# Part of an attention weight's inverse from ScalarE's Ln and Exp to VectorE's reciprocal, on eight cores

**Profiler page.** One profiled execution on the slowest core, in us unless ns is written; L12 is line 12 of the kernel. 1 busy time (PEld: TensorE's weight loads), 2 busy tenths in 40 slices (PEclk: granted clock), 3 DMA queues, 4 the chain that ended last, 5 costly groups with the idle time before them and its releaser, 6 DMA issues.

```text
span 5765.1 us, 86923 instructions; the slowest of 8 cores (5736.3 to 5765.1 us)
## 1 busy us (share of the span) xinstructions
PE 3658.7 (63%) x21056; PEld 1955.5 (34%) x21080; DVE 3042.6 (53%) x4118; ACT 2641.1 (46%) x2401; POOL 268.4 (5%) x241
## 2 busy tenths in 40 slices
PE   1699999887883455333333333324699999887881
PEld 1566666433331122001010000002566666433330
DVE  3233333464667445677777777755233333565666
ACT  2222222233333311899999999972222222333332
POOL 2000000000001133000000000002000000000003
PEclk9899999999996677555555555557899999999995
DMA  7666667799996322000000000016666666899996
GB/s 248 187 218 204 207 204 218 257 306 304 304 321 210 99 48 53 24 14 9 14 9 14 13 10 13 6 42 208 195 216 209 205 205 220 270 321 304 327 310 218
DMA packets 379447, 975.15 MB, mean 169 GB/s; under 512 B 115060, under 2 KB 155892, under 8 KB 313492
## 3 DMA queue, kind: packets, MB, share of 16 engines
q1 hardware_dynamic: 295236, 823.52, 45.7%
q10 hardware_dynamic: 73552, 112.49, 5.4%
q0 software_dynamic: 10240, 33.56, 1.7%
HBM read 806.27 MB, written 163.05 MB: 168 GB/s over the span
## 4 chain that ended last, share of the span: by engine, by line
PE 42%; DMA 17%; ACT 15%; issue 13%; DVE 10%; POOL 2%; SPq 1%; DVEq 0%; ACTq 0%; POOLq 0%
PE pp L500 35%; DMA ht<-h 8%; ACT tb L1040 8%; ACT zb L1040 6%; PE pp L515 4%; DVE zb L968 4%; DMA ys<-yo 3%; PE pp L604 1%; DMA y<-pool 1%; DMA xrow<-xs 1%; POOL xs L1215 1%; PE pp L583 1%; DMA xB<-pool 1%; DVE yac L833 1%; SPq L250 1%
## 5 line engine op out<-in xcount | busy, mean ns | idle before, releaser
L500 PE MATMUL pp<-wu,xT 128*128 x9984 | 1391.1, 270 | 101.8 <-issue 38.1
L500 PE MATMUL pp<-wq,ht 128*128 x4992 | 1154.3, 388 | 251.0 <-DMA ht<-h 113.6
L500 PEld LDWEIGHTS pp<-wu,xT 128*128 128x128 bf16 x9984 | 956.3, 96 | 517.8 <-issue 317.0
L1040 ACT ACTIVATE gel<-pp 128x512 bf16<-128x512 f32 (+1 forms) x640 | 375.0, 586 | 1308.1 <-PE pp L500 1175.9
L647 PE MATMUL pp<-eb,vp 128*65 128x512 bf16 (+3 forms) x640 | 261.1, 562 | 1000.8 <-ACT eb L1040 602.8
L818 DVE COPY hst<-pp 128x512 bf16<-128x512 bf16 (+1 forms) x640 | 265.1, 417 | 1169.9 <-PE pp L515 690.1
L1040 ACT ACTIVATE wq<-stg 128x2048 bf16<-128x2048 f32 x240 | 457.6, 1910 | 864.7 <-DMA stg<-wdn 690.3
L833 DVE TENSOR_TENSOR yac<-pp,yac 128x512 f32<-128x512 f32 x936 | 646.4, 691 | 380.9 <-PE pp L500 288.4
L500 PEld LDWEIGHTS pp<-wq,ht 128*128 128x128 bf16 x4992 | 493.6, 99 | 911.0 <-issue 498.2
L1040 ACT ACTIVATE zb<-zb 128x2048 f32<-128x2048 f32 (+1 forms) x320 | 524.6, 1640 | 0.1
L647 PEld LDWEIGHTS pp<-eb,vp 128*65 128x65 bf16 x640 | 87.4, 161 | 1179.5 <-issue 1170.5
(11 more groups left out here) (135 smaller groups left out, 2183.2 us busy)
## 6 DMA issues: line engine op xcount, KB each, us to landing
stg<-wup SPq DMA_DIRECT2D x256, 1024.0 KB, 6.4
stg<-wdn SPq DMA_DIRECT2D x256, 1024.0 KB, 11.1
ht<-h SPq DMA_DIRECT2D x288, 512.0 KB, 9.0
h<-hst ACTq DMA_DIRECT2D x288, 256.0 KB, 5.9
xrow<-xs SPq DMA_DIRECT2D x78, 256.0 KB, 3.7
ys<-yo ACTq DMA_DIRECT2D x156, 128.0 KB, 4.1
pool<-x SPq DMA_DIRECT2D x32, 512.0 KB, 3.9
ht<-h SPq DMA_DIRECT2D x32, 384.0 KB, 4.9
```

The costliest lines, as they stand in the source:

```text
L500: i = e.matmul(out, stationary[k], w_tiles[k][..., bass.ds(col, 256)], start=(k == 0), stop=(k == n - 1))
L1040: return e.activation(out=dst, in_=src, func=func, **kw)
```

**Starting point.**

| what | value |
|---|---|
| time, median of 3 runs | 5769.75 us (5756.3 to 5784.51) |
| the profiled execution's own time | 5766.66 us |
| its span (slowest core) | 5765.1 us |
| spans of the eight cores | 5736.3 to 5765.1 us |
| PE busy | 3658.7 us (63%) |
| DVE busy | 3042.6 us (53%) |
| ACT busy | 2641.1 us (46%) |
| POOL busy | 268.4 us (5%) |

**Reference program.**

```python
q0 = sqrt(kc + sum(q * q)); k0 = sqrt(kc + sum(k * k))
inner = einsum('bhld,bhsd->bhls', q, k) - q0[..., None] * k0[:, :, None, :]
arg = maximum(-inner / hyp_k, 1.0 + EPS)
dis = sqrt(hyp_k) * arccosh(arg)
attn_weight = 1.0 / (EPS + dis)
attn_weight = where(causal, attn_weight, -inf)
attn = softmax(attn_weight)
out = einsum('bhls,bhsd->bhld', attn, v)
```

**Change tried.** Of every batch the last columns (256 of a full one, 128 of a diagonal one) no longer take part in ScalarE's `at_l3` and `at_r` passes. VectorE computes them instead, in place, with a multiply-and-add and a reciprocal, after its sum of the batch that follows. ScalarE's last exponential waits for both.

```diff
+    def by_vector(widths):
+
+        return 256 if widths[3] == 512 else 128
...
+        def inverse(b):
+
+            h, Jq, jk0, widths = batch(b)
+            w = sum(widths)
+            d = ZB[b % 4][:, w - by_vector(widths):w]
+            e.wait_ge(S["at_l2"], b + 1)
+            own.done(e.tensor_scalar(out=d, in0=d, scalar1=CONSTS[:, 32 + h:33 + h],
+                                     scalar2=ATT_EPS, op0=ALU.mult, op1=ALU.add))
+            own.wait()
+            e.reciprocal(out=d, in_=d).then_inc(S["at_ri"], 1)
...
             if 1 <= b <= NBAT:
                 summed(b - 1)
+            if 2 <= b < NBAT + 2:
+                inverse(b - 2)
             if strip_ending(b - 4) is not None:
                 strip_out(strip_ending(b - 4))
...
                 z1 = ZB[(b - 1) % 4][:, 0:w1]
+                zs = ZB[(b - 1) % 4][:, 0:w1 - by_vector(batch(b - 1)[3])]
                 e.wait_ge(S["at_u"], b)
                 act(z1, z1, AF.Ln).then_inc(S["at_l2"], 1)
...
                 e.wait_ge(S["at_l2"], b)
-                act(z1, z1, AF.Ln, scale=CONSTS[:, 32 + h1:33 + h1],
+                act(zs, zs, AF.Ln, scale=CONSTS[:, 32 + h1:33 + h1],
                     bias=BIAS_ATTEPS).then_inc(S["at_l3"], 1)
             if b >= 2:
                 w2 = sum(batch(b - 2)[3])
                 e.wait_ge(S["at_r"], b - 1)
+                e.wait_ge(S["at_ri"], b - 1)
...
             if 1 <= b <= NBAT:
                 e.wait_ge(S["at_l3"], b)
-                act(z1, z1, AF.Exp, scale=-1.0).then_inc(S["at_r"], 1)
+                act(zs, zs, AF.Exp, scale=-1.0).then_inc(S["at_r"], 1)
```

More of the change, by code:

```diff
@@ L43 @@
     "qks0", "qks1", "qks2", "qt0", "qt1", "qt2",
-    "at_sc", "at_z", "at_sq", "at_l1", "at_u1", "at_u", "at_l2", "at_l3", "at_r",
+    "at_sc", "at_z", "at_sq", "at_l1", "at_u1", "at_u", "at_l2", "at_l3", "at_r", "at_ri",
     "at_E", "at_M", "at_av", "at_ev", "rs0", "rs1", "at_rc", "rd0", "rd1", "rb0", "rb1", "at_ot",
```

**Predicted.** ScalarE was taken to bound the attention stage: 54.6 us of removed columns, less a few microseconds lost at successive diagonal batches, with VectorE's 335 us fitting its idle time, gave a 48 us gain and 5722 us; range 5695 to 5775 us.

**Outcome.** Change in run time: -1.1%.

| | before | after |
|---|---|---|
| median of the runs timed together | 5766.8 us (5756.3 to 5784.51, 4 runs) | 5711.02 us (5688.11 to 5715.77, 4 runs) |
| profiled execution, its span | 5766.66 us, 5765.1 us | 5715.77 us, 5714.2 us |
| DVE busy | 3042.6 us | 3283.6 us |
| ACT busy | 2641.1 us | 2587.1 us |

The ratio of the times is 0.9892, with a 95% interval of 0.9856 to 0.9929: the kernel became faster by about 1%, 56 us between the medians. ScalarE is busy for 54.0 us less and VectorE for 241 us more.

A forecast was written before the change was run, and what follows sets the result against it.

The forecast's parts named there:

- ScalarE bounds the stage: Attention stage: ScalarE never waits; 65,536 columns fewer in its two passes, at 0.83 ns each, save 54.6 us in all.
- VectorE's price: New scaling and reciprocal on VectorE: about 2.5 us a full and 1.5 us a diagonal batch, 335 us in all.
- It fits in VectorE's idle time: Attention stage: some 315 us of new work against 410 us idle on VectorE, which ends just short of being the bound.
- Where the work was put doesn't hinder: Last exponential starts 7.3 us after the next batch's sum has ended; the new work takes 2.5 us of that.
- A few microseconds would be lost where diagonal batches follow one another: Successive diagonal batches, where VectorE is the longer: a few microseconds lost, leaving a gain of 48 us.
- The way to the other side: Reciprocal at 12 ns a column adds some 480 us to VectorE, about 5845 us; slower by over 0.5% given 0.11.
- 8.3 to 9.2 ns a column: VectorE's reciprocal at eight times its measured column, from the skill's repeat count: VectorE binds by a little, about 5735 us.

**Why the prediction was right.**

The measured cause of the 56 us: ScalarE, which bounds the attention stage and never waits in it, was relieved of 65,536 columns (32,768 in each of two passes), and the stage became 54.0 to 54.5 us shorter on all eight cores, while VectorE did the moved work in time in which it had been idle.

- **ScalarE bounds the stage, and 65,536 columns at 0.83 ns are worth 54.6 us.** Right. From the first to the last start of the final exponential it took 1509.8 us before and 1455.8 us after. With ScalarE's passes cut and nothing computed in their place, the stretch was 1455.7 us and the kernel 0.9908 of its old time. The stretch misses both passes of the first batch and one of the second, which are 0.4 us of the 54.6.
- **VectorE's price, 335 us for all batches.** The right size, 13% too high: the new instructions take 280.5 us, and VectorE waits 16.5 us between the scaling and the reciprocal (0.10 us each time, where 0.17 stood). The reciprocal took 1.753 us for 256 columns and 0.953 us for 128 where 1.9 and 1.0 had been drawn out from rows of 4 and 16 columns; the scaling 0.35 and 0.28 us where at most 0.43 and 0.29 stood. That the slope between the tiny rows came out as 6.9 ns a column, near the measured 6.25, is in part luck. The 4-column reciprocal took 160 to 178 ns before the change, but 119 to 179 ns after it, and 120 ns with the same 16-column row (252 ns) would have given 11 ns a column.
- **It fits in VectorE's idle time, which it nearly fills.** It fits, with more room than forecast. VectorE was idle for 429.6 us of the 1509.8 us. Taking off 335 us of work and ScalarE's 54 us would have left some 41 us, and 132.8 us were left, as the work was cheaper and its records overlap in part. The waits for ScalarE in 1360 us fell from 347 to 69.5 us. With the same work done on spare buffers and ScalarE's passes left whole, the kernel took 1.0015 of its old time (0.999 to 1.004), and the stretch 1510.0 us. With twice as many columns moved VectorE was the bound: the stretch grew to 1582.6 us and the kernel took 5833.44 us.
- **Where the work was put doesn't hinder.** Right: the inverse ended 3.0 us or more before the exponential that needs it started, in every batch on every core, and 4.8 us or more away from the two ends of the stage.
- **A few microseconds would be lost where diagonal batches follow one another, so 48 us and not 54.6.** This step missed. The stretch is the same to 0.2 us with and without the work on VectorE. VectorE's turn is indeed the longer one there (8.71 us against ScalarE's 7.66 us between two squares and their logarithms), but it works ahead: its square was ready 5.89 us early, and still 4.04 us early one batch later. Away from the two ends of the stage, no square, sum or inverse on any core was ready less than 1.05 us before ScalarE started on it.
- **The way to the other side, a reciprocal of 12 ns a column and 5845 us.** It didn't come: (1753 - 953) / 128 = 6.25 ns, and 6.25 ns again from 256 to 512 columns, (3353 - 1753) / 256. The sum behind 5845 us isn't given. 480 us of new work in 430 us of idle time would lengthen the kernel by 50 us, to about 5817 us; 5845 us needs nearly 30 us more of idle time that VectorE can't fill. With twice the columns moved, when VectorE was the bound, 46.7 us of its time stayed idle.

The Trainium skill ("VectorE: DVE Perf Modes", "First, the fixed hardware budget") names a repeat count of 8 for the reciprocal. From it the prediction had estimated 8.3 to 9.2 ns a column and about 5735 us, as VectorE would then bind by a little. The runs differ: 6.25 ns is six times the 1.04 ns that a column of the square costs, (2291 - 1491) / 768, and the measurement decides.

**What to carry to other kernels.**

Where one engine never waits in a stage, work moved off it is worth exactly its own time, whatever it costs the other engine, as long as that engine stays ahead. Here two passes of 0.83 ns a column on ScalarE were replaced by 6.25 + 0.52 ns on VectorE, four times as much (and 280.5 us against 54.6 us with the fixed part of each instruction), and still the stage gained all of ScalarE's share. The limit is near: VectorE at 91% busy cost nothing, and the next 65,536 columns lengthened the stage by 127 us. Where between the two it lies was not measured. To see how near it is, look in the trace for the least time that the other engine's result is ready before it is needed, here 1.05 us.

Take the price of the other engine from two shapes of the same operation that are as wide as can be had; tiny ones can mislead, as one of 4 columns changed from 169 to 139 ns on average between two kernels. And compare the stage by the first and last start of one of its instructions, which here agreed within 0.5 us among cores where whole executions of the kernel before, timed again later, spread over 50 us (14 executions).

**What the runs showed of the hardware.**

- VectorE's reciprocal costs 6.25 ns a column from 128 to 512 columns (953, 1753 and 3353 ns), with about 153 ns besides.
- The scaling with two operations, f32 in place in SBUF, costs (347 - 280) / 128 = 0.52 ns a column, half of what the same kind of instruction costs from PSUM ((1277 - 607) / 640 = 1.05 ns, 1024 and 384 columns of the bounding). The Trainium skill ("VectorE: DVE Perf Modes", "The perf-mode tier table") lists a `tensor_scalar` on f32 in SBUF at twice the basic rate, and the trace agrees.
- The reciprocal of 4 columns took 169 ns on average before and 139 ns after (119 to 179 ns, median 120). After the change, between 3000 and 3100 us of core 1, it took 0.12 us where it started before the record of a wide reciprocal had ended, 0.16 us behind a copy and 0.18 us where nothing overlapped it, so its length in the record seems to depend on what stands ahead of it.
